# Bias tiles spread over the selection units, the gate chain and the weight preparation moved on VectorE, and more filler transposes

## The edit

The split of the five bias tiles is done one tile ahead of each of the units 13 to 17, in place of all five ahead of unit 16. One filler transpose goes ahead of each of the units 0 to 17, and TensorE's wait for the remaining key parts is before unit 4 in place of 9. The gate chain of the first pair is cut after its first two steps, and its rest runs in the second pair, between the query parts and the key parts. The weight preparation is divided: all up to the first weight product, then a piece ahead of each of the additions after the MLP, and the last step behind them; the spectral filter waits for three of its steps and the block attention for all 38. The fillers ahead of the block attention are 62 in place of 40, and around the feed-forward's transposes 26 in place of 8 and 18 in place of 7.

```diff
--- before.py
+++ after.py
@@ -838,9 +838,10 @@
                 pe.wait_ge(*split_lo.at(it, 3))
                 pe.wait_ge(*qr_ev.at(it, 2 * TILES))
                 for u in range(18):
-                    if u == 9:
+                    if u == 4:
                         pe.wait_ge(*split_lo.at(it, 7))
                         pe.wait_ge(*split_hi.at(it, 6))
+                    warm(1, 2 if u < 4 else 3)
                     slot_unit(u)
                     for t in {3: (0, 1), 9: (2, 3), 13: (4,)}.get(u, ()):
                         values(t)
@@ -947,7 +948,7 @@
 
 
                 loaded(pe, "dft_w", "dft_r", "l1_w1", "l1_w2", "idft")
-                pe.wait_ge(*prep.at(0, NPREP))
+                pe.wait_ge(*prep.at(0, 3))
                 pe.wait_ge(*m2_ev.at(it, TILES))
                 for g in range(2):
                     r = slice(64 * g, 64 * g + 64)
@@ -1037,7 +1038,8 @@
                 warm(7, 2)
                 channels_ready(ln3["yT"], ln3["yV"])
                 qkv(qkv2_mm, l2_wqkv)
-                warm(40, 0)
+                warm(62, 0)
+                pe.wait_ge(*prep.at(0, NPREP))
                 pe.wait_ge(*qk2_hi.at(it, 2 * NAT))
                 pe.wait_ge(*qk2_ev.at(it, 4 * NAT))
                 pe.wait_ge(*v2_ev.at(it, NAT))
@@ -1066,9 +1068,9 @@
                 out_proj(a2, NAT, l2_wproj, 3)
 
 
-                for last in ln_transposes(it, fq_b, NAT, yn, 8, 8, (2, 0)):
+                for last in ln_transposes(it, fq_b, NAT, yn, 8, 26, (2, 0)):
                     last.then_inc(ln4["tr"].sem, 1)
-                warm(7, 5, 0)
+                warm(18, 5, 0)
                 channels_ready(ln4["yT"], ln4["yV"])
                 pe.wait_ge(*a2["res"].at(it, NAT))
                 for m in range(6):
@@ -1294,6 +1296,14 @@
                         last = nc.scalar.copy(dst, src)
                     last.then_inc(sl_hi.sem, 1)
 
+                def bias_first(t):
+                    n = rows_of(t)
+                    act.wait_ge(rel_in[t].sem, (it + 1) * 16 * (2 if t < 4 else 6))
+                    if t == 4:
+                        act.wait_ge(rel_second.sem, (it + 1) * 16 * 6)
+                    nc.scalar.copy(bias_slots(t)[0:n, :, 0], relsel[0:n, REL_AT[t]].rearrange("p k h -> p h k")
+                                   ).then_inc(b_high.sem, 1)
+
                 split_high(0, q_ev)
                 for u in range(2 * TILES):
                     p, hf = divmod(u, 2)
@@ -1303,18 +1313,11 @@
                                    ps[0:n, rel_bank(u), 0:2 * REL6].rearrange("p (k h) -> p k h", h=HH)
                                    ).then_inc(qr_ev.sem, 1)
                 split_high(1, k_mm)
-                for u in range(BIAS_AT):
-                    slot_first(u)
-
-                act.wait_ge(*rel_mask.at(it, 1))
-                for t in REL_ORDER:
-                    n = rows_of(t)
-                    act.wait_ge(rel_in[t].sem, (it + 1) * 16 * (2 if t < 4 else 6))
-                    if t == 4:
-                        act.wait_ge(rel_second.sem, (it + 1) * 16 * 6)
-                    nc.scalar.copy(bias_slots(t)[0:n, :, 0], relsel[0:n, REL_AT[t]].rearrange("p k h -> p h k")
-                                   ).then_inc(b_high.sem, 1)
-                for u in range(BIAS_AT, SLOT_UNITS):
+                for u in range(SLOT_UNITS):
+                    if u == BIAS_AT:
+                        act.wait_ge(*rel_mask.at(it, 1))
+                    if BIAS_AT <= u < BIAS_AT + TILES:
+                        bias_first(REL_ORDER[u - BIAS_AT])
                     slot_first(u)
                 exps(it, a0, groups0, lambda u: [(slice(0, WROWS), 0, 0, 196, 0), (slice(0, WROWS), 196, 196, 392, 1)]
                      if u < 2 * HEADS else [(slice(0, 64), 0, 0, 256, 0), (slice(64, 128), REST, REST, 256, 0),
@@ -1511,10 +1514,14 @@
                 step(v.reciprocal(f_iw2[:], f_aw2[:]))
                 for k in range(2):
                     step(v.tensor_tensor(f_w1[:, k], f_w1[:, k], f_aw1[0:96], ALU.mult))
+                    yield
                 for m in range(6):
                     step(v.tensor_tensor(f_w2[:, m], f_w2[:, m], f_iw2[:], ALU.mult))
+                    if m == 3:
+                        yield
                 for w, q in ((f_w1, fq1), (f_w2, fq2)):
                     step(v.tensor_scalar(w[:], w[:], 7.0, -8.0, ALU.min, ALU.max))
+                    yield
                     step(v.tensor_scalar(q[:], w[:], ROUND, ROUND, ALU.add, ALU.subtract))
                 assert done[0] == NPREP, done
 
@@ -1608,6 +1615,58 @@
                         normalise(i // GROUP - 2)
                 normalise(len(groups) - 1)
 
+            nlink = [0]
+
+            def chained(ins):
+
+                nlink[0] += 1
+                ins.then_inc(link, 1)
+                dve.wait_ge(link, nlink[0])
+
+            def over_experts(col):
+                return gs[:, col].unsqueeze(2).to_broadcast([128, NAT, EXPERTS])
+
+            def gate_first(it):
+                logits = ps[:, 6, 0:NAT * EXPERTS].rearrange("p (t e) -> p t e", e=EXPERTS)
+                dve.wait_ge(*g_mm.at(it, 1))
+                chained(v.tensor_reduce(gs[:, 0], logits, AX.X, ALU.max))
+                v.tensor_tensor(gl[:, 0], logits, over_experts(0), ALU.subtract).then_inc(g_sub.sem, 1)
+
+            def gate_rest(it):
+                dve.wait_ge(*g_exp.at(it, 1))
+                chained(v.reduce_sum(gs[:, 1], gl[:, 1], AX.X))
+                chained(v.reciprocal(gs[:, 2], gs[:, 1]))
...
+                chained(v.tensor_copy(gate_parts[:, cols, 0], gate[:, cols]))
+                v.tensor_tensor(gate_parts[:, cols, 1], gate[:, cols], gate_parts[:, cols, 0].bitcast(F32),
+                                ALU.subtract).then_inc(g_parts.sem, 1)
+
             dve.wait_ge(x_loaded.sem, 16)
             ln(0, ln1, TILES, x_in, yn1, EPS_L0)
             for it in range(PAIRS):
@@ -1624,19 +1683,21 @@
                     dve.wait_ge(*split_hi.at(it, n + 1))
                     v.tensor_tensor(q_split[:, hfs, 1, cols], qT[:, hfs, cols], q_split[:, hfs, 0, cols].bitcast(F32),
                                     ALU.subtract).then_inc(split_lo.sem, 1)
+                if it:
+                    gate_rest(it - 1)
                 for n, (hf, rest) in enumerate(((0, False), (1, False), (0, True), (1, True))):
                     dve.wait_ge(*split_hi.at(it, 3 + min(n, 2) + 1))
                     v.scalar_tensor_tensor(split_part(1, hf, 1, rest), source_part(1, hf, rest), -SCALE,
                                            split_part(1, hf, 0, rest).bitcast(F32), ALU.mult, ALU.subtract
                                            ).then_inc(split_lo.sem, 1)
                 for u in range(SLOT_UNITS):
-                    if u == BIAS_AT:
-                        for n, t in enumerate(REL_ORDER):
-                            r = rows_of(t)
-                            dve.wait_ge(*b_high.at(it, n + 1))
-                            parts = bias_slots(t)[0:r]
-                            v.tensor_tensor(parts[:, :, 1], relsel[0:r, REL_AT[t]].rearrange("p k h -> p h k"),
-                                            parts[:, :, 0].bitcast(F32), ALU.subtract).then_inc(b_low.sem, 1)
+                    if BIAS_AT <= u < BIAS_AT + TILES:
+                        n, t = u - BIAS_AT, REL_ORDER[u - BIAS_AT]
+                        r = rows_of(t)
+                        dve.wait_ge(*b_high.at(it, n + 1))
+                        parts = bias_slots(t)[0:r]
+                        v.tensor_tensor(parts[:, :, 1], relsel[0:r, REL_AT[t]].rearrange("p k h -> p h k"),
+                                        parts[:, :, 0].bitcast(F32), ALU.subtract).then_inc(b_low.sem, 1)
                     dve.wait_ge(*sl_mm.at(it, u + 1))
                     for dst, src in slot_parts(u)[1]:
                         last = v.tensor_copy(dst, src)
@@ -1663,14 +1724,16 @@
                 ln(it, ln2, TILES, x_mid, yn, EPS_L0, sum0, a0["res"])
                 loaded(dve, "l0_ln2_gb")
                 evac_half(it, ln2["tr"], TILES, ln2["yV"], ln2_gb)
-                if it == 0:
-                    prepare(it)
+                preparing = prepare(it) if it == 0 else iter(())
                 for t in range(TILES):
+                    next(preparing, None)
                     n = rows_of(t)
                     dve.wait_ge(*m2_mm.at(it, t + 1))
                     dve.wait_ge(*xmb_ready.at(it, t + 1))
                     v.tensor_tensor(x_perm[0:n, t], ps[0:n, t % 3, 0:DIM], x_mid[0:n, t], ALU.add
                                     ).then_inc(m2_ev.sem, 1)
+                for _ in preparing:
+                    pass
 
 
                 if it + 1 < PAIRS:
@@ -1796,57 +1859,12 @@
                 evac_half(it, a3["otr"], NAT, a3["oV"])
                 ln(it, ln6, NAT, x, a_tok, EPS_LN, sum3, a3["res"])
                 evac_half(it, ln6["tr"], NAT, ln6["yV"])
-                nlink = [0]
-
...
```

(42 more changed lines are left out.)

## The program it belongs to

```python
# layer 0: attention in 14 x 14 windows, the relative position terms are added to the scores
attn = jnp.einsum('bqc,bkc->bqk', q * scale, k)
rel_h = jnp.einsum('bhwc,hkc->bhwk', r_q, Rh)
rel_w = jnp.einsum('bhwc,wkc->bhwk', r_q, Rw)
attn = attn.reshape(-1, WIN, WIN, WIN, WIN) + rel_h[..., None] + rel_w[..., None, :]
...
y = jax.nn.gelu(y @ mlp_w1 + mlp_b1, approximate=False) @ mlp_w2 + mlp_b2
...
# feed-forward of layer 2: weights divided by their scales, clipped to -8..7, rounded
def _quant_w(w, alpha_w):
    return round_pass(jnp.clip(w / alpha_w[:, None], QN, QP))
...
t = t + _L2_attn_ref(_ln_t(t), L2_attn_w_qkv, L2_attn_w_ln, L2_attn_w_proj)
t = t + _L2_ffn_ref(_ln_t(t), L2_ffn_w1, L2_ffn_b1, L2_ffn_alpha_w1, L2_ffn_alpha_a1, L2_ffn_w2, L2_ffn_b2, L2_ffn_alpha_w2, L2_ffn_alpha_a2)
t = t + _L3_attn_ref(_ln_t(t), L3_attn_w_qkv, L3_attn_w_proj, L3_attn_b_proj)
# the experts: softmax of 8 gate logits, the two largest are chosen and their weights normalised
t = t + _L3_ffn_ref(_ln_t(t), L3_ffn_gate_w, L3_ffn_gate_bank, L3_ffn_up_bank, L3_ffn_down_bank)
```

## The kernel as it stood

| what | before |
|---|---|
| median of 3 runs | 763.98 us (763.41 to 766.46) |
| the profiled execution, and its span | 764.36 us, 762.6 us |
| TensorE / VectorE / ScalarE busy | 87% / 59% / 42% of the span |
| mean granted TensorE clock | 0.932 of full speed |
| pair 0 / pair 1 / experts, from the trace | 0 to 322 / 322 to 630 / 630 to 763 us |
| second product of the MLP, pair 0, first three tiles | 131.71 to 137.80 us, clock 1.00 |
| last preparation step, and the first addition behind it | 140.08 and 140.88 us |
| gate chain of pair 0 on VectorE, and the copy of pair 1's queries behind it | 322.43 to 328.30 us, and 328.21 us |
| product that this copy reads, TensorE | 16 matmuls, 3.76 us from 325.40 us |
| VectorE idle ahead of the key parts of pair 1 | 6.24 us, to 337.27 us |
| TensorE idle before the first transposes of the feed-forward | 2.07 us, to 231.63 us; clock 0.50 from 234 to 238 us |
| seven fillers behind them, and the feed-forward's first product | 1.12 us from 238.63 us, and 239.66 us |

### One profiled run, no edit

How to read it: one execution, slowest core, us unless ns; L and a number is a source line. 1 busy time by engine, 2 the same in 40 slices (tenths; PEclk the granted TensorE clock), 3 DMA queues, 4 the chain that set the end, 5 groups by cost and what they waited for, 6 DMA issues and landing times.

```text
span 762.6 us, 12894 instructions
## 1 busy us (share of the span) xinstructions
PE 665.1 (87%) x4751; PEld 517.8 (68%) x4759; DVE 447.8 (59%) x1167; ACT 320.8 (42%) x797; POOL 148.0 (19%) x198
## 2 busy tenths in 40 slices
PE   4979889799887899898988999898789988999991
PEld 4667676667764777767767677776567777667771
DVE  3388868546667688557886204646677856222220
ACT  4566653013743366156676301545336620223330
POOL 5420002105002200122000201300220010456543
PEclk9978999899997999995899999859899998999997
DMA  3294020000000000120003410500000010232331
GB/s 95 87 229 109 2 67 1 20 23 1 1 2 1 1 1 3 47 88 20 2 2 116 103 41 27 131 1 1 1 1 1 1 43 5 43 48 43 47 37 21
DMA packets 19963, 28.81 MB, mean 38 GB/s; under 512 B 4009, under 2 KB 15883, under 8 KB 19774
## 3 DMA queue, kind: packets, MB, share of 16 engines
q1 hardware_dynamic: 14846, 23.03, 10.8%
q0 software_dynamic: 5056, 4.96, 4.4%
HBM read 20.56 MB, written 7.41 MB: 37 GB/s over the span
## 4 chain that ended last, share of the span: by engine, by line
PE 62%; DVE 19%; issue 5%; DMA 5%; ACT 5%; POOL 3%; SPq 0%; POOLq 0%; ACTq 0%; DVEq 0%
PE ps L725 16%; PE ps L1171 5%; PE ps L1030 5%; DMA out<-e_o,scatter_at 4%; PE ps L1006 4%; PE ps L706 3%; PE ps L1117 3%; PE ps L877 3%; PE ps L892 2%; POOL rstd L582 2%; PE ps L1109 2%; PE ps L1053 2%; PE ps L1188 2%; ACT shared_work L1247 2%; PE ps L761 2%
## 5 line engine op out<-in xcount | busy, mean ns | idle before, releaser
L1247 ACT ACTIVATE shared_work<-ps,neg_max 98x196 f32<-98x196 f32 (+3 forms) x360 | 128.7, 416 | 77.1 <-DVE neg_max L1594 75.9
L1594 DVE TENSOR_REDUCE neg_max<-ps 98x2 f32<-98x392 f32 (+3 forms) x168 | 96.0, 573 | 33.8 <-PE ps L1053 14.1
L582 POOL TENSOR_TENSOR rstd<-veps,half_neg 128x1 f32<-128x1 f32 x52 | 28.3, 551 | 430.8 <-DVE veps L1533 430.8
L706 PE MATMUL ps<-ident 112*128 112x112 f32 x728 | 96.8, 283 | 8.4 <-DMA shared_spec<-in_l_sel 7.8
L1606 DVE COPY shared_work<-ps 128x512 f32<-128x512 f32 (+2 forms) x144 | 85.6, 597 | 11.9 <-PE ps L1030 6.8
L706 PEld LDWEIGHTS ps<-ident 112*128 112x128 f32 x728 | 85.7, 156 | 9.6 <-DMA shared_spec<-in_l_sel 7.8
L1171 PE MATMUL ps<-e_w,e_yT 96*128 x184 | 67.0, 486 | 0.5 <-ACT e_yT L1432 0.5
L1030 PE MATMUL ps<-ident,shared_work 128*128 128x128 f32 x288 | 47.0, 288 | 0.0
L667 POOL DMA_INDIRECT out<-e_o,scatter_at x23 | 36.4, 1581 | 45.4 <-DMA out<-e_o,scatter_at 31.1
L1899 DVE COPY heT<-ps 128x384 f32<-128x384 f32 x23 | 12.8, 557 | 50.3 <-PE ps L1180 50.3
L1171 PEld LDWEIGHTS ps<-e_w,e_yT 96*128 96x128 f32 x184 | 32.4, 189 | 13.6 <-issue 1.0
(11 more groups left out here) (287 smaller groups left out, 1303.0 us busy)
## 6 DMA issues: line engine op xcount, KB each, us to landing
e_w<-in_e_gu SPq DMA_DIRECT2D x8, 576.0 KB, 11.0
e_d<-in_e_down SPq DMA_DIRECT2D x1, 2304.0 KB, 9.7
rel_scratch<-shared_rows SPq DMA_DIRECT2D x8, 248.1 KB
w_l_w<-in_l_w SPq DMA_DIRECT2D x2, 576.0 KB, 5.6
shared_k_tok<-in_f_w SPq DMA_DIRECT2D x2, 576.0 KB, 9.1
x_in<-in_x SPq DMA_DIRECT2D x2, 480.0 KB, 6.7
w_l_wqkv<-in_l_wqkv SPq DMA_DIRECT2D x2, 432.0 KB
shared_rows<-rel_scratch SPq DMA_DIRECT2D x12, 64.3 KB
```

The source lines that it names most:

```text
L582: nc.gpsimd.tensor_tensor(rstd[:, t:t + 1], veps[:, t:t + 1], half_neg[:, t:t + 1], ALU.pow).then_inc(L["rstd"].sem, 1)
L706: tp(ps[:, bank, c0:c0 + 112], ident[0:112, :], ident[0:112, 0:112])
L1247: last = nc.scalar.activation(P[r, u % 3, c0:c1], ps[r, u % 3, s0:s0 + c1 - c0], ACT.Exp, bias=neg_max[r, u, n:n + 1], scale=-1.0)
L1594: last = v.tensor_reduce(neg_max[r, i, 0:n], ps[r, i % 3, c0:c0 + n * w].rearrange("p (n w) -> p n w", w=w), AX.X, ALU.min)
```

## Expected

TensorE was taken to set the end where the change acts, losing pauses and low-clock stretches after them: 764.0 - 6.3 - 0.7 - 8 - 2 + 2 = 749.0 us, less 1 us for a holding clock: 748 us, range 740 to 757.

## On the chip

The kernel now needs 2.8% more time.

The changed kernel takes 786.17 us (785.28 to 804.1), the kernel before 763.86 us: 1.028 of it, 95% interval 1.025 to 1.031. It is slower by 22 us, where 16 us less were forecast. The profiled execution took 785.28 us with a span of 783.5 us, against 764.36 and 762.6.

The account below looks back on a forecast made before the run.

Parts of the forecast that it names:

- weight preparation: Pair 0: VectorE steps keep pace with the tiles once divided, removing TensorE's pause and half-clock matmuls; about 6.3 us gained.
- gate chain: Rest of the chain fits into VectorE's 6.24 us gap, and the queries of pair 1 start 0.7 us earlier.
- block attention: Twenty-two more fillers, about 2.2 us, cover a 2.7 us pause: 7 us gained in pair 1, 1 us in pair 0.
- feed-forward: Fillers remove the 2.07 us pause and the low clock, worth 2.2 us; 11 fillers cost 1.2: 1 us net per pair.
- a clock that might hold: Bias stage: a clock holding through it would give some 4 us more in a pair; 1 us taken off for that.
- a loss of 2 us: Bias stage: eighteen fillers of 0.12 us load a nearly full TensorE; 1 us lost in each pair.
- The fillers ahead of the units: Bias stage: eighteen fillers of 0.12 us on a nearly full TensorE; 1 us lost in each pair.
- The clock in that stage: Bias stage: the low clock after the bias pause was expected to stay.
- The bias tiles between the units: Bias stage: VectorE has the same work, so a pause of some 3 us in place of 3.59.
- strongest case for a slower kernel, 766 us: Low clock only moved; 2 us for slots, 5 us filler at half clock, preparation still delaying additions; chance of slower 0.02.

## Looking back

### Why the prediction was wrong

The prediction counted gains of 17 us (weight preparation, gate chain, block attention, feed-forward), 1 us for a clock that might hold, and a loss of 2 us, and came to 748 us. The main cause of the measured 786 us is that one filler transpose of 112 rows ahead of each of the 18 selection units, whose matmuls have 32 rows, made the selection stage 15.6 and 13.5 us longer in the two pairs. Without these 18 fillers the stage takes 25.0 and 24.9 us in place of 39.4 and 39.3. The fastest execution of the changed kernel without them took 751.2 us against 764.0 us of the kernel before on the same chip (ratio 0.984, interval 0.978 to 0.989), but the medians of all executions were alike, 769.1 and 769.3 us: in the traced one a longer window attention took 22 us.

**The fillers ahead of the units: the step that failed.** The prediction priced 18 fillers at 0.12 us each and took 1 us a pair for them. The price of the filler itself was right: six in a row take 0.72 us, and the same 18 in three blocks made the stage 0.7 and 0.8 us longer. What it left out is what a filler does to its neighbours. Four units next to each other took 0.91 us before, in 8 matmuls of 392 columns that overlap; with a filler of 112 rows ahead of each they took 0.80 us each, and behind a unit of 392 columns 0.26 us passed without a weight load at full clock, 0.45 us at half clock, before the filler's weights were loaded. With fillers of 32 rows, four units and four fillers took 1.36 us, 0.34 us for a unit with its filler, and the stage 25.3 and 25.0 us. So of the 0.57 us more for a unit (0.80 in place of 0.23) some 0.1 us come with a filler of 32 rows and some 0.46 us with its 112 rows; how these divide into wait and lost overlap, no run separates. With fillers of 112 rows in the selection's own type the stage stayed at 39.5 and 40.0 us, and six fillers in a block in place of one at each unit took nearly all of the loss away (25.7 and 25.7 us). So it is a filler of 112 rows at every unit, not the number of fillers, the type or the transpose mode. The Trainium skill, page TensorEngine Tiling (Array Packing), section Key Properties, says that "Changing tiling mode (not just tile) drains the TensorE", and that different tiles can run in parallel. The traces agree: 0.26 us without a load at the step from a 32-row matmul of 392 columns to 112 rows, none among the 32-row matmuls.

**The clock in that stage.** The prediction had the full clock there and only the low clock behind the bias pause. With the fillers it fell to 0.50 at 37 us, with TensorE counted as busy for all of the 26.4 us that followed, and the units went from 0.80 to 1.33 us apart. In pair 0 the 18 units took 28.2 us in place of 9.8, 18.4 us more. In the kernel before plus these fillers, where the clock fell at about 42 us, ten units cost 4.5 us more at full clock; by that rate 8 of the 18.4 us are the lost overlap and the waits, and some 10 us the low clock, an estimate. Of the sum, 3.59 us were a pause ahead of the bias transposes before, which is gone, so the stage is 15.6 us longer and not 18. That fillers keep the clock up here was not assumed, but that they do no harm to it was. The fall is not caused by the fillers alone: without them it came at about 40 us, and in pair 1 of the kernel before at about 345 us, both times ahead of the bias pause; with the same fillers in three blocks it came only in that pause, after 48.6 us. The low clock by itself costs at most some 2 us in the units: without fillers all 18 took 12.0 us in place of 9.8 although it fell at 40 us. What the runs do not show is why it falls.

**The window attention behind it.** It is 4.6 and 4.4 us longer, since the low clock lasted until 88 us in place of 61.5. In the five experiments' traces the same attention took anything from 58.6 us, where the clock rose as early as before, to 75.6 us, where it rose only some 16 us before the end, with and without these fillers. So this part, 9 us of the 21, is seen in the trace but not tied to the change.

**The weight preparation: right.** 6.3 us were forecast and 6.3 measured (41.4 to 35.1 us). The timeline after shows the second product of the MLP in one piece and the additions between the preparation's steps:

```profile
151.40 9.99 PE L725 MATMUL ps<-w_l_w,shared_rows 128*98 128x192 f32 x60 [0.49 <-ACT shared_rows L1335]
...
152.66 0.95 DVE L1516 TENSOR_TENSOR shared_k_tok<-shared_k_tok,shared_work 96x768 f32<-96x768 f32 x1
153.69 0.36 DVE L1733 TENSOR_TENSOR a_tok<-ps,x_mid 98x192 f32<-98x192 f32 x1
```

60 matmuls in 9.99 us at full clock, where before the product stood still for 3.48 us and 24 of them then took 6.96 us at half clock.

**The block attention: right.** 22 more fillers were to cover a pause and keep the clock up; 7 and 1 us were forecast, 8.8 and 1.3 us came. The pause ahead of the head transposes is 0.76 us in place of 2.7, and the clock stays at 1.00 in both pairs:

```profile
198.80 6.11 PE L706 MATMUL ps<-ident 112*128 112x112 f32 x62
205.67 0.63 PE L1007 MATMUL ps<-ident,slots_rows 128*128 128x128 f32 x4 [0.76 <-DVE slots_k_tok L1767]
```

```profile
522.00:531.00 9.00, 8.22 (x61) 6.55 (x60) 5.80 (x11) 7.02 (x19) 0.00 (x0) 1.00 0.00 0
```

All five kernels with 62 fillers here took 30.6 us in both pairs, whatever stood ahead of the selection units. With 40, it was 31.8 and 39.4 us in the kernel before and 39.4 and 31.9 us in that kernel with the fillers ahead of the units: the low clock lay now in one pair, now in the other.

The Trainium skill, page TensorE: Matmul & The Clock Gate, section Part 4: PE-mode transpose, says that the full clock does not engage for transposes, which do not count as busy in the same way. Here 6.1 us of nothing but transposes, behind matmuls at a clock of 1.00, ran and were followed at 1.00, and in the selection stage rounded matmuls in place of transposes changed nothing; the measurement decides.

**The feed-forward: right.** More fillers around its first transposes were to remove a pause and the low clock behind it: 1 us a pair was forecast, 0.8 and 0.6 us came. The pause is 0.34 us in place of 2.07 in pair 0, and the clock is 1.00 from 236 to 252 us and, in pair 1, from 553 to 570 us.

**The gate chain: a small miss.** Moving the rest of the chain behind the query parts of the next pair was to start the query copies 0.7 us earlier; the moved steps did fit ahead of the key parts, with 1.16 us to spare. From the start of the queries' product to the relative position product, which reads the copies, it is 4.3 us before and 4.4 us after (325.40 to 329.68 us and 337.46 to 341.83 us), so nothing that counts had waited for the copies. The stretch was 0.7 us longer in this trace, where the clock was 0.73 on average from 333 to 336 us, and unchanged at 19.4 us with the fillers in blocks.

**The bias tiles between the units: no gain, as forecast.** Splitting them one by one was to leave a pause of some 3 us. Without the fillers it is 1.75 us in place of 3.59, so its size was missed, but the units ahead of it run longer, and the stage takes 25.0 and 24.9 us, before 23.8 and 25.8.

The prediction's strongest case for a slower kernel, 766 us, was right in direction and wrong in size: it had the fillers paid by their own length at half clock, 5 us in all, where 18 of them cost 14 us in each pair by what they did to the matmuls around them.

### What to carry to other kernels

A filler is only as cheap as its own length where its neighbours have its shape: before one is put between matmuls that use a part of the array's rows, look whether those overlap in the trace (here 8 matmuls in 0.91 us), and give the filler the same rows, or put the fillers in one block. Fill pauses, not stretches in which TensorE is already busy: the 22 fillers more in a real pause of 2.7 us were worth up to 8.8 us, the 18 among busy units cost 14 us in each pair. And a time that depends on how long a low clock lingers must be compared stage by stage, as one execution against another differed by up to 17 us in one stage.

### What the runs showed of the hardware

- The clock can fall to 0.50 while TensorE counts as busy: for 3.60 of 3.60 us ahead of the fall at 37 us and 26.4 of 26.4 behind it, with weight loads in 2.07 of those 3.60 us. Without any fillers it fell at about 40 us.
- Once low, it can stay low through most of an attention of dense small matmuls: 58.6 to 75.6 us for the same instructions in fourteen stretches of seven kernels.
- Going from a matmul of 32 rows and 392 columns to one of 112 rows leaves 0.26 us without a weight load at 2.4 GHz and 0.45 us at 1.2 GHz; behind 128 columns it is 0.13 us at 1.2 GHz. 32-row matmuls of different row groups overlap: 8 of 392 columns in 0.91 us.
